# L1_ffn of a decoder kernel: one bank of expert outputs weighed by ScalarE and summed by TensorE, with the shared experts and the routed bias in the same PSUM bank

## The chip, the cores and the metric

One Trainium2 chip, eight cores. Each core runs the same program on its own copy of the data, with its own batch of the eight put first; the cores exchange nothing. The metric is the device time of one execution in microseconds, that of the slowest core.

## The reference, cut to what matters

The whole is a decoder of four layers with 256 tokens and 128 features for each of 8 batches: attention, cross-attention and a feed-forward part in turn, each behind a layer norm and added to x. What is changed lies in the feed-forward part of layer 1, a mixture of 16 routed and 2 shared experts, each one 128x128 matrix:

```python
def _L1_ffn_ref(u, centroids, expert_biases, Wr, br, Ws, bs):
    TOP_K = 2
    N_s = Ws.shape[0]                                   # 2
    raw_scores = jnp.einsum('bsd,ed->bse', u, centroids)
    s = jax.nn.softmax(raw_scores + expert_biases, axis=-1)
    topk_vals, topk_idx = jax.lax.top_k(s, TOP_K)
    g_topk = jnp.sum(jax.nn.one_hot(topk_idx, N_r, dtype=s.dtype) * topk_vals[..., None], axis=-2)
    xe = jnp.einsum('bsd,eod->bseo', u, Wr) + br
    routed = jnp.einsum('bse,bseo->bso', g_topk, xe)
    shared = (jnp.einsum('bsd,eod->bso', u, Ws) + jnp.sum(bs, axis=0)) / N_s
    return u + routed + shared
# ...
x = x + _L1_ffn_ref(_layernorm(x, axis=-1), ...)
```

So for every token the outputs of all 16 experts are computed, weighed with g_topk (14 of 16 weights are zero) and added to x + u, with the weighed biases br, the mean of the two shared experts and the mean of their biases bs.

## The kernel before

Each core holds its 256 tokens as T = 2 tiles of 128 tokens (t = 0 and 1), all in SBUF, and goes through the layers one after another. Each layer is one block: every engine has a queue of its own, the engines meet at semaphores, and at the end of a block all of them meet at a barrier. In the trace the barrier shows as a wait on the queue of the line that opens or closes a block (L1614 here, L1896 for the layer before). Nothing schedules the instructions: each engine runs its own in the order in which the code stands.

`l1_mixture` (L1591 to L1709) works like this. VectorE makes the norm (`norm_scales`, `normalise`: L107 to L120), TensorE transposes the rows h into hT, ScalarE copies hT to SBUF, and TensorE multiplies it with the router's matrix. VectorE takes the logits (L1344), and `Router.vector` makes the softmax with one exponential on ScalarE (L1663), the two largest of 16 and a dense table of weights, `router.weights`, 128 x 2 x 16, the same tile as `scores`.

Meanwhile TensorE computes the experts. `quad(q)` (L1632) multiplies tile t with four experts at once (128x512, one whole PSUM bank). There are QUADS = 4 quads of WIDE = 4 experts for each of the two tiles, and HELD = 3 quads have banks: quad q of tile t lies in bank (2q + t) mod 6, so quad 3 takes the banks of quad 0 and waits until VectorE has read them (L1653). A matmul of 32-bit data shows as two records in the trace. The shared experts (L1640) go to half of bank 6, the routed bias (weights transposed at L1647, copied by ScalarE at L1665, multiplied with `ybias` at L1651) to the other half. Bank 7 has the transposes. After its work TensorE runs dummy matmuls on zeros, `hold` (L140), which write nothing that is used.

VectorE does the mixture itself. `own` and `tail` count its steps on semaphores. For each quad, expert and tile one instruction adds weight times output to `acc` (L1690, 32 of them); each waits for the step before the last, that is for its own tile's previous addition:

```python
dve.wait_ge(acc_step, own.n - T + 1)
own.done(dve.scalar_tensor_tensor(acc[:, t, :], quad_ps(q, t)[:, e * P:(e + 1) * P], router.weights[:, t, n:n + 1],
                                  acc[:, t, :], ALU.mult, ALU.add))
```

Then it adds the shared experts (L1696), the shared biases (L1699) and the routed bias (L1702), two instructions each, copies acc to x (L1705) and takes the statistics for the next norm (L1708). The next layer is L2_attn (`head_attention`), which begins with the norm on VectorE (L107) and matmuls of constants on TensorE (L775). The experts' weights come by DMA in four parts for each layer, all issued from SP ahead of the cross-attention of layer 1 (L2304).

## Time and profile before

| what | us |
| --- | --- |
| median of 3 runs without the profiler | 401.99 (401.67 to 403.95) |
| the profiled execution, its own time | 404.03 |
| its span, from the first to the last instruction of the slowest core | 402.2 |
| spans of the eight cores | 392.4 to 402.2 |

The profiled execution is one more run, with the hardware profiler on. All durations below are from it. Times in the rows count from the start of the core's span. PE is TensorE, PEld its weight loads, DVE VectorE, ACT ScalarE, POOL GpSimd, SP SyncE. Rows of a timeline give the start, the busy time, engine, line and operation, the tiles written and read, how many instructions are merged in the row, and in brackets the idle time just before it and what ended it. "DVEq" and "PEq" are the sequencers of these engines.

### The profile page before, as it was taken

The numbers are of one execution on the slowest core, as the hardware profiler recorded it, in microseconds if no ns is written. First come the engines' busy times: TensorE is split into PE (matmuls) and PEld (weight loads), VectorE is DVE, ScalarE is ACT, GpSimd is POOL, SyncE is SP. The second block draws the span as 40 slices with busy tenths as digits, with TensorE's granted clock in tenths as the row PEclk, the third lists the DMA queues.
The fourth block names the chain that finished last, engine by engine and source line by source line (L and its number), as shares of the span: only waits on it lengthen the run. The fifth ranks groups of instructions, "written<-read, shape, count | busy, mean of one in ns | idle before, by whom it ended". The sixth has DMA issues, their size and how long they took to land. (4 is left out here: it accounts for less than half of the span.)

```text
span 402.2 us, 6945 instructions; the slowest of 8 cores (392.4 to 402.2 us)
## 1 busy us (share of the span) xinstructions
PE 331.7 (82%) x2541; PEld 215.6 (54%) x2541; DVE 200.9 (50%) x674; ACT 132.7 (33%) x298; POOL 50.3 (13%) x74
## 2 busy tenths in 40 slices
PE   0799998879458899879769778999986878878997
PEld 0577786447214555435324435787853445525886
DVE  3837656665974671548681435742137354125123
ACT  2256653745202105210115224232111722243550
POOL 2402021200000210000010100008913000100000
PEclk9999999996885999989998999999999999689999
DMA  7990000000000000299000000069519000000200
GB/s 178 281 320 4 2 2 2 2 0 2 0 2 1 0 3 2 45 311 369 7 2 2 0 2 1 6 126 203 92 47 359 12 2 2 0 2 1 107 0 13
DMA packets 11506, 25.26 MB, mean 63 GB/s; under 512 B 968, under 2 KB 8400, under 8 KB 10192
## 3 DMA queue, kind: packets, MB, share of 16 engines
q1 hardware_dynamic: 11472, 24.82, 21.7%
q8 instruction: 20, 0.33, 0.3%
q14 instruction: 14, 0.11, 0.1%
HBM read 24.61 MB, written 0.20 MB: 62 GB/s over the span
## 5 line engine op out<-in xcount | busy, mean ns | idle before, releaser
L140 PE MATMUL psum<-still 128*128 128x512 bf16 x195 | 55.2, 417 | 10.0 <-PEq L249 4.8
L140 PEld LDWEIGHTS psum<-still 128*128 128x128 bf16 x195 | 19.5, 106 | 33.6 <-issue 19.3
L1506 PE MATMUL psum<-L_ffn_hT,experts_L_ffn 128*128 128x256 f32 x128 | 29.4, 381 | 0.6 <-DVE L_ffn_hidden L1569 0.6
L1506 PEld LDWEIGHTS psum<-L_ffn_hT,experts_L_ffn 128*128 128x128 f32 x128 | 23.6, 190 | 5.2 <-issue 1.5
L1013 DVE TENSOR_REDUCE L_attn_nmax<-psum 128x16 f32<-128x2048 f32 x9 | 20.4, 2288 | 6.6 <-PE psum L784 3.6
L1458 POOL TENSOR_TENSOR L_ffn_hidden<-L_ffn_hidden,L_ffn_spread 128x512 f32<-128x512 f32 x16 | 19.8, 1273 | 27.1 <-DVE L_ffn_hidden L1569 26.8
L958 ACT ACTIVATE L_attn_p<-psum 128x1024 f32<-128x1024 f32 x18 | 17.4, 1021 | 12.2 <-PE psum L807 12.2
L1569 DVE TENSOR_TENSOR L_ffn_hidden<-L_ffn_gate,psum 128x512 f32<-128x512 f32 x17 | 11.7, 688 | 19.5 <-ACT L_ffn_gate L1538 19.5
L582 DVE TENSOR_TENSOR l0a_sT<-psum,w_consts 128x1024 f32<-128x1024 f32 x16 | 18.8, 1219 | 3.3 <-PE psum L292 3.3
L1538 ACT ACTIVATE L_ffn_gate<-psum 128x512 f32<-128x512 f32 x17 | 10.2, 598 | 24.8 <-PE psum L1506 24.8
L128 DVE TENSOR_TENSOR x<-x,psum 128x256 f32<-128x256 f32 (+1 forms) x9 | 4.8, 538 | 26.0 <-PE psum L1525 11.3
L1832 ACT ACTIVATE L_ffn_hidden<-psum,w_L_ffn 128x256 f32<-128x256 f32 x32 | 13.1, 476 | 10.0 <-PE psum L1780 9.9
L1780 PE MATMUL psum<-L_ffn_hT,experts_L_ffn 128*128 128x256 f32 x64 | 16.1, 384 | 0.0
L1789 PE MATMUL psum<-L_ffn_hidden,experts_L_ffn 128*128 128x256 f32 x64 | 15.6, 379 | 0.0
L1494 PE MATMUL psum<-L_ffn_hidden,experts_L_ffn 128*128 128x256 f32 x64 | 14.7, 381 | 0.3 <-POOL L_ffn_hidden L1458 0.3
L1494 PEld LDWEIGHTS psum<-L_ffn_hidden,experts_L_ffn 128*128 128x128 f32 x64 | 12.1, 190 | 2.4 <-POOL L_ffn_hidden L1458 0.8
L799 PE MATMUL psum<-L_attn_qz,L_attn_kT 32*128 32x512 f32 x72 | 11.2, 690 | 2.3 <-ACT L_attn_mz L954 2.3
L1789 PEld LDWEIGHTS psum<-L_ffn_hidden,experts_L_ffn 128*128 128x128 f32 x64 | 12.2, 190 | 1.7
L1780 PEld LDWEIGHTS psum<-L_ffn_hT,experts_L_ffn 128*128 128x128 f32 x64 | 11.9, 190 | 1.8 <-issue 0.2
L301 PE MATMUL psum<-w_ident,l0a_h 128*128 128x128 f32 x16 | 4.0, 336 | 9.7 <-ACT l0a_h L451 9.7
L779 PE MATMUL psum<-L_attn_kz,L_attn_qT 32*128 32x512 f32 x72 | 9.7, 627 | 1.3 <-ACT v L952 1.3
L1260 DVE TENSOR_REDUCE L_xattn_nmax<-psum 128x32 f32<-128x2048 f32 x2 | 4.6, 2292 | 12.1 <-PE psum L1176 12.1
(458 smaller groups left out, 626.6 us busy)
## 6 DMA issues: line engine op xcount, KB each, us to landing
experts_L_ffn<-in_L_ffn_experts SPq DMA_DIRECT2D x4, 1536.0 KB, 16.9
L_ffn_spread<-scratch SPq DMA_DIRECT2D x8, 512.0 KB, 14.3
experts_L_ffn<-in_L_ffn_experts SPq DMA_DIRECT2D x4, 1024.0 KB, 10.7
w_L_attn<-in_L_attn SPq DMA_DIRECT2D x1, 1360.5 KB, 9.9
x<-in_x SPq DMA_DIRECT2D x4, 256.0 KB, 6.3
experts_L_ffn<-in_L_ffn_experts SPq DMA_DIRECT2D x4, 256.0 KB, 5.9
L_ffn_spread<-scratch SPq DMA_DIRECT2D x1, 1024.0 KB, 4.2
w_L_xattn<-in_L_xattn SPq DMA_DIRECT2D x1, 833.0 KB, 16.9
```

The lines of the kernel that those rows point to most:

```text
L140: pe.matmul(net.psum[:, bank, :], net.still[:, 0:P], net.still[:], start=True, stop=True)
L582: dve.tensor_tensor(sT[:, t].rearrange("p (a c) s -> p a c s", c=2), scores(t), tril_kq.unsqueeze(1).unsqueeze(1).to_broadcast([P, 4, 2, P ...
L799: pe.matmul(ps[:, bank + i, :], kT[lane(i), keys], qz[lane(i), :, queries], start=not masked, stop=False)
L958: act.activation(p[:, i // 2, 8 * (i % 2):8 * (i % 2) + 8, :], ps[:, bank:bank + 2, :].rearrange("p a (h s) -> p (a h) s", s=P), ACT.Exp, ...
L1013: dve.tensor_reduce(nmax[:, n, :], ps[:, bank:bank + 4, :].rearrange("p a (h s) -> p (a h) s", s=P), X, ALU.max, negate=True).then_inc(s1_ ...
L1458: pool.tensor_tensor(hidden[:, n % RING], hidden[:, n % RING], spread[:, u:u + PAIR, :], ALU.mult).then_inc(hidden_ready, 1)
L1494: last = pe.matmul(y_ps, piece(n, j, parts - 1), hidden[:, n % RING, j, :], start=not started, stop=(n == steps - 1 and j == PAIR - 1))
L1506: last = pe.matmul(up_ps(n, i)[:, j * S:(j + 1) * S], piece(n, j, i), hT[:], start=True, stop=True)
L1569: dve.tensor_tensor(hidden[:, n % RING].rearrange("p j s -> p (j s)"), gate[:, n % 2].rearrange("p j s -> p (j s)"), up_ps(n, 1), ALU.mult ...
L1780: last = pe.matmul(up_ps(n)[:, j * S:(j + 1) * S], experts[:, PAIR * n + j, 0:P], hT[:], start=True, stop=True)
L1789: last = pe.matmul(y_ps(e), experts[:, PAIR * n + j, P:2 * P], hidden[:, n % RING, j, :], start=(first and j == 0), stop=(final and j == P ...
L1832: last = act.activation(hidden[:, n % RING, j, :], up_ps(n)[:, j * S:(j + 1) * S], ACT.Gelu, bias=w["b1"][:, PAIR * n + j:PAIR * n + j + 1])
```

## The change

Quad 1 of tile 1 (COPIED = 1, four of the 32 weighted outputs) is no longer added by VectorE. VectorE doubles its four weights (`twice`), ScalarE multiplies the four outputs with them into `product` in SBUF, and TensorE adds these with identity matmuls to bank 6. There they meet the shared experts and the routed bias, in one accumulation for each tile (`mix_ps`); the weights wT are doubled by ScalarE as well, as everything in the bank is halved at the end. VectorE adds the shared biases ahead of the router and closes with one pair of instructions that halve bank 6, add acc and write x directly. `written[t]` keeps the step that last wrote acc of tile t, so that each addition waits for just that. On TensorE quad 3 moves ahead of the transposes of the weights, and the dummies at the end go from 14 to 6.

```diff
@@ -1596,17 +1596,20 @@
     ps, ident = net.psum, net.ident
     QUADS = E // WIDE
     HELD = 3
+    COPIED = 1
     with layer(nc, net, name) as (sem, sb):
         router = Router(name, w, E, 2, 0, None, sem, sb)
         h, hT = sb("h", [P, T, P]), sb("hT", [P, S])
         wT = sb("wT", [E, S])
         acc = sb("acc", [P, T, P])
         bias = sb("bias", [P, P])
+        twice, product = sb("twice", [P, WIDE]), sb("product", [P, WIDE, P])
+        doubled, product_ready, mix_psum = sem("doubled"), sem("product_ready"), sem("mix_psum")
         norm_step, h_ready, hT_psum, hT_ready = sem("norm_step"), sem("h_ready"), sem("hT_psum"), sem("hT_ready")
-        quad_psum, shared_psum, wT_psum, wT_ready, bias_psum = sem("quad_psum"), sem("shared_psum"), sem("wT_psum"), sem("wT_ready"), sem("bias_psum")
+        quad_psum, wT_psum, wT_ready = sem("quad_psum"), sem("wT_psum"), sem("wT_ready")
         acc_step, tail_step = sem("acc_step"), sem("tail_step")
         hT_ps, logits_ps, wT_ps = ps[:, 7, 0:S], ps[:, 7, S:S + T * E], ps[0:E, 7, 0:S]
-        shared_ps, bias_ps = ps[:, 6, 0:S], ps[:, 6, S:2 * S]
+        mix_ps = ps[:, 6, 0:P], ps[:, 6, P:S]
 
         def quad_ps(q, t):
             return ps[:, (2 * q + t) % (2 * HELD), :]
@@ -1637,22 +1640,23 @@
 
                 for t in range(T):
                     for n in range(N_SHARED):
-                        last = pe.matmul(shared_ps[:, t * P:(t + 1) * P], hT[:, t * P:(t + 1) * P], w["shared"][:, n * P:(n + 1) * P],
-                                         start=(n == 0), stop=(n == N_SHARED - 1))
-                last.then_inc(shared_psum, 1)
+                        pe.matmul(mix_ps[t], hT[:, t * P:(t + 1) * P], w["shared"][:, n * P:(n + 1) * P], start=(t == 0 and n == 0), stop=False)
                 for q in range(HELD):
                     quad(q)
+                pe.wait_ge(acc_step, T * (2 + WIDE))
+                quad(HELD)
                 pe.wait_ge(router.routed, 1)
                 for t in range(T):
                     last = pe.matmul(wT_ps[:, t * P:(t + 1) * P], router.weights[:, t, :], ident, start=True, stop=True)
                 last.then_inc(wT_psum, 1)
                 pe.wait_ge(wT_ready, 1)
                 for t in range(T):
-                    last = pe.matmul(bias_ps[:, t * P:(t + 1) * P], wT[:, t * P:(t + 1) * P], w["ybias"], start=True, stop=True)
-                last.then_inc(bias_psum, 1)
-                pe.wait_ge(acc_step, T * (1 + WIDE))
-                quad(HELD)
-                hold(pe, net, 7, 14)
+                    pe.matmul(mix_ps[t], wT[:, t * P:(t + 1) * P], w["ybias"], start=False, stop=False)
+                for e in range(WIDE):
+                    pe.wait_ge(product_ready, e + 1)
+                    last = pe.matmul(mix_ps[1], ident, product[:, e, :], start=False, stop=(e == WIDE - 1))
+                last.then_inc(mix_psum, 1)
+                hold(pe, net, 7, 6)
 
             @block.scalar
             def _(act):
@@ -1661,8 +1665,12 @@
                 act.wait_ge(router.raw_ready, 1)
                 act.wait_ge(router.shifted, 1)
                 act.activation(router.scores[:], router.raw[:], ACT.Exp).then_inc(router.scored, 1)
+                act.wait_ge(doubled, 1)
+                act.wait_ge(quad_psum, T * (COPIED + 1))
+                for e in range(WIDE):
+                    act.activation(product[:, e, :], quad_ps(COPIED, 1)[:, e * P:(e + 1) * P], ACT.Copy, scale=twice[:, e:e + 1]).then_inc(product_ready, 1)
                 act.wait_ge(wT_psum, 1)
-                act.copy(wT[:], wT_ps).then_inc(wT_ready, 1)
+                act.mul(wT[:], wT_ps, float(N_SHARED)).then_inc(wT_ready, 1)
 
             @block.vector
             def _(dve):
@@ -1671,40 +1679,39 @@
                 dve.wait_ge(norm_step, NORM_STEPS)
                 dve.wait_ge(router.set_up, 2)
                 normalise(dve, net, 0, h, h_ready)
-                own = Steps(dve, acc_step, 0, T * (E + 4))
-                tail = Steps(dve, tail_step, 0, 2 + T)
+                own = Steps(dve, acc_step, 0, T * (2 + E) - WIDE)
+                tail = Steps(dve, tail_step, 0, 1 + 2 * T)
+                written = [0, 0]
                 dve.wait_ge(h_ready, T)
                 for t in range(T):
                     own.done(dve.tensor_tensor(acc[:, t, :], h[:, t, :], net.x[:, t, :], ALU.add))
                 tail.done(dve.tensor_tensor(bias[:], w["bs"][:, 0:P], w["bs"][:, P:2 * P], ALU.add))
+                tail.settle()
+                own.settle()
+                for t in range(T):
+                    own.done(dve.scalar_tensor_tensor(acc[:, t, :], bias[:], 1.0 / N_SHARED, acc[:, t, :], ALU.mult, ALU.add))
+                    written[t] = own.n
                 router.gather(dve, 0, logits_ps.rearrange("p (t e) -> p t e", t=T))
                 router.vector(dve)
                 dve.wait_ge(router.routed, 1)
+                dve.tensor_scalar(twice[:], router.weights[:, 1, WIDE * COPIED:WIDE * (COPIED + 1)], float(N_SHARED), None, ALU.mult).then_inc(doubled, 1)
                 for q in range(QUADS):
                     for e in range(WIDE):
-                        for t in range(T):
+                        for t in range(1 if q == COPIED else T):
                             if e == 0:
                                 dve.wait_ge(quad_psum, T * q + t + 1)
                             n = q * WIDE + e
-                            dve.wait_ge(acc_step, own.n - T + 1)
+                            dve.wait_ge(acc_step, written[t])
                             own.done(dve.scalar_tensor_tensor(acc[:, t, :], quad_ps(q, t)[:, e * P:(e + 1) * P], router.weights[:, t, n:n + 1],
                                                               acc[:, t, :], ALU.mult, ALU.add))
-                dve.wait_ge(shared_psum, 1)
-                dve.wait_ge(bias_psum, 1)
+                            written[t] = own.n
+                own.close()
+                dve.wait_ge(mix_psum, 1)
+                own.settle()
                 for t in range(T):
-                    dve.wait_ge(acc_step, own.n - T + 1)
-                    own.done(dve.scalar_tensor_tensor(acc[:, t, :], shared_ps[:, t * P:(t + 1) * P], 1.0 / N_SHARED, acc[:, t, :], ALU.mult, ALU.add))
+                    tail.done(dve.scalar_tensor_tensor(net.x[:, t, :], mix_ps[t], 1.0 / N_SHARED, acc[:, t, :], ALU.mult, ALU.add))
                 for t in range(T):
-                    dve.wait_ge(acc_step, own.n - T + 1)
-                    own.done(dve.scalar_tensor_tensor(acc[:, t, :], bias[:], 1.0 / N_SHARED, acc[:, t, :], ALU.mult, ALU.add))
-                for t in range(T):
-                    dve.wait_ge(acc_step, own.n - T + 1)
-                    own.done(dve.tensor_tensor(acc[:, t, :], bias_ps[:, t * P:(t + 1) * P], acc[:, t, :], ALU.add))
-                own.settle()
-                own.close()
-                tail.done(dve.tensor_copy(net.x[:, 0:T, :], acc[:]))
-                tail.settle()
-                for t in range(T):
+                    dve.wait_ge(tail_step, 2 + t)
                     tail.done(dve.bn_stats(net.stats[:, t, :], net.x[:, t, :]))
                 tail.close()
```

The order of the instructions on VectorE, from the rows of h to the next layer. Before:

```order
L1678 TENSOR_TENSOR L_ffn_acc<-L_ffn_h,x 128x128 x2
L1679 TENSOR_TENSOR L_ffn_bias<-w_L_ffn 128x128
L1344 TENSOR_TENSOR L_ffn_raw<-psum,w_L_ffn 128x32
...
L1395 TENSOR_TENSOR L_ffn_scores<-L_ffn_raw,L_ffn_seen 128x32
L1690 SCALAR_TENSOR_TENSOR L_ffn_acc<-psum,L_ffn_scores,L_ffn_acc 128x128 x32
L1696 SCALAR_TENSOR_TENSOR L_ffn_acc<-psum,L_ffn_acc 128x128 x2
L1699 SCALAR_TENSOR_TENSOR L_ffn_acc<-L_ffn_bias,L_ffn_acc 128x128 x2
L1702 TENSOR_TENSOR L_ffn_acc<-psum,L_ffn_acc 128x128 x2
L1705 COPY x<-L_ffn_acc 128x256
L1708 BN_STATS stats<-x 128x6 x2
```

And now:

```order
L1687 TENSOR_TENSOR L_ffn_acc<-L_ffn_h,x 128x128 x2
L1688 TENSOR_TENSOR L_ffn_bias<-w_L_ffn 128x128
L1692 SCALAR_TENSOR_TENSOR L_ffn_acc<-L_ffn_bias,L_ffn_acc 128x128 x2
L1344 TENSOR_TENSOR L_ffn_raw<-psum,w_L_ffn 128x32
...
L1395 TENSOR_TENSOR L_ffn_scores<-L_ffn_raw,L_ffn_seen 128x32
L1697 TENSOR_SCALAR L_ffn_twice<-L_ffn_scores 128x4
L1705 SCALAR_TENSOR_TENSOR L_ffn_acc<-psum,L_ffn_scores,L_ffn_acc 128x128 x28
L1712 SCALAR_TENSOR_TENSOR x<-psum,L_ffn_acc 128x128 x2
L1715 BN_STATS stats<-x 128x6 x2
```

The pair with the shared biases stands ahead of the router, four weighted additions are gone, and of the seven instructions between the last of them and the statistics two are left.

The order on TensorE, from the shared experts (`w_L_ffn`) through the quads (`experts_L_ffn`), the transposed weights, the routed bias and the dummies (`still`) to the next layer's constants (`late_keys`). Before:

```order
L1640 MATMUL psum<-w_L_ffn,L_ffn_hT 128x128 x4
L1636 MATMUL psum<-experts_L_ffn,L_ffn_hT 128x512 x6
L1647 MATMUL psum<-w_ident,L_ffn_scores 16x128 x2
L1651 MATMUL psum<-w_L_ffn,L_ffn_wT 128x128 x2
L1636 MATMUL psum<-experts_L_ffn,L_ffn_hT 128x512 x2
L140 MATMUL psum<-still 128x512 x14
L1614 UNCONDITIONAL_BRANCH
L770 UNCONDITIONAL_BRANCH
L775 MATMUL psum<-late_keys,ident_bf 128x512 x4
```

And now:

```order
L1643 MATMUL psum<-w_L_ffn,L_ffn_hT 128x128 x4
L1639 MATMUL psum<-experts_L_ffn,L_ffn_hT 128x512 x8
L1650 MATMUL psum<-w_ident,L_ffn_scores 16x128 x2
L1654 MATMUL psum<-w_L_ffn,L_ffn_wT 128x128 x2
L1657 MATMUL psum<-L_ffn_product,w_ident 128x128 x4
L140 MATMUL psum<-still 128x512 x6
L1617 UNCONDITIONAL_BRANCH
L770 UNCONDITIONAL_BRANCH
L775 MATMUL psum<-late_keys,ident_bf 128x512 x4
```

The last two quad matmuls stand ahead of the weights, and four identity matmuls with the products stand in place of eight of the dummies. On ScalarE four activations that write `product` stand between the exponential and the transposed weights.

## Rows read from the trace of the kernel before

**Rows 1.** The page: span, engines, and the first step of the chain of waits.

```profile
span 402.2 us, 6945 instructions; the slowest of 8 cores (392.4 to 402.2 us)
PE 331.7 (82%) x2541; PEld 215.6 (54%) x2541; DVE 200.9 (50%) x674; ACT 132.7 (33%) x298; POOL 50.3 (13%) x74
364.27 0.04 issue
```

**Rows 2.** Cores: span and mean granted TensorE clock, the two slowest.

```profile
core 0: 402.2 us, clock 0.949
core 5: 399.6 us, clock 0.949
```

**Rows 3.** Timeline of VectorE, core 0, from the biases to the next layer.

```profile
180.54 0.29 DVE L1679 TENSOR_TENSOR L_ffn_bias<-w_L_ffn 128x128 f32<-128x128 f32 x1
181.77 0.19 DVE L1344 TENSOR_TENSOR L_ffn_raw<-psum,w_L_ffn 128x32 f32<-128x32 f32 x1 [0.94 <-PE psum L1629]
...
185.01 2.42 DVE L1690 SCALAR_TENSOR_TENSOR L_ffn_acc<-psum,L_ffn_scores,L_ffn_acc 128x128 f32<-128x128 f32 x9 [0.26 <-DVEq L1408]
187.65 6.04 DVE L1690 SCALAR_TENSOR_TENSOR L_ffn_acc<-psum,L_ffn_scores,L_ffn_acc 128x128 f32<-128x128 f32 x23 [0.22 <-DVE L_ffn_acc L1690]
193.60 0.48 DVE L1696 SCALAR_TENSOR_TENSOR L_ffn_acc<-psum,L_ffn_acc 128x128 f32<-128x128 f32 x2
193.99 0.48 DVE L1699 SCALAR_TENSOR_TENSOR L_ffn_acc<-L_ffn_bias,L_ffn_acc 128x128 f32<-128x128 f32 x2
...
194.91 0.29 DVE L1705 COPY x<-L_ffn_acc 128x256 f32<-128x256 f32 x1
195.24 0.49 DVE L1708 BATCH_NORM_STATS2 stats<-x 128x6 f32<-128x128 f32 x2
196.11 0.25 DVE L107 BATCH_NORM_AGGREGATE moments<-stats 128x2 f32<-128x6 f32 x2 [0.39 <-PEq L1614]
```

**Rows 4.** Timeline of TensorE, core 0, from the shared experts to the next layer.

```profile
181.58 1.14 PE L1640 MATMUL psum<-w_L_ffn,L_ffn_hT 128*128 128x128 f32 x8
182.55 5.32 PE L1636 MATMUL psum<-experts_L_ffn,L_ffn_hT 128*128 128x512 f32 x12
187.80 0.61 PE L1647 MATMUL psum<-w_ident,L_ffn_scores 128*16 128x128 f32 x4
188.86 0.71 PE L1651 MATMUL psum<-w_L_ffn,L_ffn_wT 16*128 16x128 f32 x4 [0.45 <-ACT L_ffn_wT L1665]
189.50 1.98 PE L1636 MATMUL psum<-experts_L_ffn,L_ffn_hT 128*128 128x512 f32 x4
191.32 3.19 PE L140 MATMUL psum<-still 128*128 128x512 bf16 x14
196.11 1.02 PE L775 MATMUL psum<-late_keys,ident_bf 128*128 128x512 bf16 x4 [1.61 <-PEq L1614]
```

**Rows 5.** Timeline of ScalarE, core 0, the copy of the transposed weights.

```profile
188.44 0.36 ACT L1665 COPY L_ffn_wT<-psum 16x256 f32<-16x256 f32 x1 [5.71 <-PE psum L1647]
```

**Rows 6.** Timeline of VectorE in the layer before, two instructions, the second reading the first.

```profile
171.29 0.29 DVE L2032 TENSOR_SCALAR L_xattn_s<-psum 128x128 f32<-128x128 f32 x1 [1.65 <-PE psum L1934]
171.62 0.29 DVE L2034 TENSOR_REDUCE L_xattn_nmax<-L_xattn_s 128x2 f32<-128x128 f32 x1
```

**Rows 7.** Groups of VectorE in 177 to 196 us: count, busy us, mean ns.

```profile
L1690 DVE SCALAR_TENSOR_TENSOR L_ffn_acc<-psum,L_ffn_scores,L_ffn_acc 128x128 f32<-128x128 f32 x32 | 8.5, 343 | 0.5 <-DVEq L1408 0.3 <-DVE L_ffn_acc L1690 0.2
...
L107 DVE BATCH_NORM_AGGREGATE moments<-stats 128x2 f32<-128x6 f32 x2 | 0.2, 165 | 1.1 <-PEq L1896 1.1
```

**Rows 8.** Groups of ScalarE by form, whole span: count, busy us, mean ns, idle.

```profile
L950 ACT ACTIVATE L_attn_kz<-L_attn_kT,w_consts 128x256 f32<-128x256 f32 x7 | 3.1, 501 | 2.6 <-DVE L_attn_kT L988 2.5
...
L486 ACT ACTIVATE l0a_Wo<-w_L_attn 128x128 f32<-128x128 f32 x1 | 0.4, 388 | 0.0
```

**Rows 9.** Windows, core 0: length, busy us by engine, granted clock, DMA share, GB/s.

```profile
177.00:182.40 5.40, 4.73 (x23) 2.69 (x24) 3.42 (x18) 0.37 (x1) 0.18 (x2) 0.81 0.96 330
...
187.90:193.40 5.50, 5.05 (x22) 2.46 (x22) 5.50 (x23) 0.36 (x1) 0.00 (x0) 1.00 0.58 245
```

## The prediction

> **What bounds the kernel now.** I read the page first, then the chain of waits, then the timeline of one engine at a time for the edited layer. The page shows TensorE busy for 82% of the span [rows 1], but that is a mean over layers with different limits, and much of it is the dummy matmuls on `still`. The chain that ended last can be followed back only to 364.27 us, and its steps lie in the last layer [rows 1]; it says nothing of L1_ffn. All cores run the same program without exchanging anything; core 0 ends last at 402.2 us and the next one is at 399.6 [rows 2].
>
> So the stage is read from its own timelines. VectorE [rows 3] adds the router bias at 181.77 after 0.94 us of idleness, finishes routing, starts the mixture at 185.01, and from there to 195.73 (195.24 + 0.49) shows just one gap, of 0.22 us. Its order is 32 weighted additions, three pairs of small additions (193.60, 193.99 and a third pair like them), a copy and two statistics. Then the barrier between layers follows, and both VectorE and TensorE start the next layer at 196.11 [rows 3, 4]. TensorE had ended its last dummy at 191.32 + 3.19 = 194.51 and waited 1.61 us for that barrier [rows 4]; ScalarE's only work in this stretch is a 0.36 us copy [rows 5]. VectorE sets this stage, so the change is priced on VectorE, with TensorE as the one that could overtake it.
>
> **What the durations are.** One weighted addition is 343 ns long on average [rows 7], but the next starts sooner: nine of them take 2.42 us, so the pitch is (2.42 − 0.34)/8 = 0.26 us, and the later 23 give (6.04 − 0.34)/22 = 0.26 [rows 3]. That pitch holds because two chains (t = 0 and t = 1) alternate: each addition waits for the one before the last, which is over after 0.34. An instruction that waits for its immediate predecessor starts 0.04 us behind its end: the reduction at 171.62 behind a 0.29 us instruction at 171.29 [rows 6]. The small additions have a pitch of 0.20 (two pairs start 0.39 apart) and take 0.28 each (0.48 for a pair less one pitch) [rows 3].
>
> **The change, part by part, on VectorE.**
> Quad 1 loses the additions of t = 1. Before: 8 × 0.26 = 2.07 us from its first addition to quad 2. After: four additions of t = 0, each waiting for the one just before it, so 0.34 + 0.04 = 0.38 us each, 1.53 us with the step into quad 2. Saved: 0.54. No row has four such additions chained; the bounds are the alternating pitch (0.26, saving 1.03) and the chained pitch, whose waits are the kind that rows 6 show. I take the chained one.
> The new `twice` is one 128x4 instruction ahead of the mixture. Small independent instructions of 165 ns come two in 0.25 us [rows 3, 7], a pitch of 0.09; bounds 0 to 0.20 (if the next waited for its end). I take 0.10 lost.
> The tail. Before: from the start of the last weighted addition (193.34, one pitch ahead of 193.60) to the end of the statistics, 195.73, is 2.39 us. After: the last addition is now waited for (0.38), then two final additions with pitch 0.20 that write x themselves, so the first statistic starts 0.40 after the first of them, the second 0.20 later and takes 0.28: 0.38 + 0.40 + 0.20 + 0.28 = 1.26. Saved: 1.13.
> The shared-bias additions now stand ahead of the router. They cost two more instructions: bias ends at 180.54 + 0.29 = 180.83, the settle adds 0.04, the pair 0.48, so they end near 181.35, and the logits come at 181.77 [rows 3]. The 0.94 us of waiting hides them with 0.4 to spare; without that cover they would cost 0.5.
> Sum: 0.54 − 0.10 + 1.13 = 1.57 us less before the barrier. What is late next there is checked below.
>
> One page of the Trainium skill says otherwise about the chained additions. The profile's row for dependent instructions has one starting after its predecessor's end [rows 6], against 0.26 for the alternating ones [rows 3]. The Trainium skill, page "VectorE: DVE Perf Modes", section "The DRAIN you can't avoid", says that a next instruction cannot start before the pipe is empty whether or not a semaphore stands between, so that waits between chained instructions cost nothing extra. By that rule the four additions would keep the pitch of 0.26, which is rival 2 below; by the rows they don't, and the rows of this case differ from it by 0.12 us an addition.
>
> **TensorE.** It must have the shared sum, the routed bias and the four products in bank 6 when VectorE asks. Quad 2's matmuls end with the next instruction at 187.80 [rows 4]. Quad 3 now comes directly behind; its wait is for quad 0's additions, over at 185.11 + 7 × 0.26 + 0.34 = 187.27, so it costs nothing (if that cover were gone, everything behind it on TensorE would slip by the same amount). Its weights were asked for with the others and quads 0 to 2 did not wait [rows 4]. Four records at (187.80 − 182.55)/12 = 0.44 us: quad 3 ends its issue at 189.55. The transposes of the weights started 0.64 ahead of ScalarE's copy (187.80 to 188.44) [rows 4, 5]: ScalarE starts at 190.19. The copy is now an activation with a factor; 0.36 before, at most 0.50 for a 128x256 one [rows 5, 8], I take 0.42, and 0.06 to TensorE: 190.67. The two bias matmuls take 0.64 (188.86 to 189.50): 191.31. The four identity matmuls are shaped like the shared ones, 8 records in 0.97 (181.58 to 182.55), plus 0.17 of tail: bank 6 is complete at about 192.45 [rows 4]. VectorE asks at 185.01 + 0.10 + 8 × 0.26 + 1.53 + 15 × 0.26 + 0.22 + 0.38 = about 193.2. Slack just under 0.8 us.
> The six dummies then take 6 × 0.22 = 1.3 us (14 took 3.19 [rows 4]) and end at 193.9, ahead of VectorE's end near 194.1, and TensorE idles less before the next layer than the 1.61 us of now, so I expect no colder clock there. In this stretch the granted clock is 1.00, that is 2.4 GHz, where the layer's start had 0.81 [rows 9].
>
> **ScalarE.** The four products start when both the doubled weights (185.2) and the fourth quad matmul (182.55 + 8 × 0.44 + 0.17 = 186.2) are there. A 128x128 activation takes 388 ns, and 501 ns is a 128x256 one with a per-partition factor [rows 8]; four lie between 1.1 and 2.0 us and end by 188.2, three microseconds before TensorE wants them. Cost nothing. They read another bank than the additions at that time. What is queued behind them on ScalarE is only the wT activation, whose input comes at 190.2.
>
> **Against the clock of the runs.** The profiled execution took 404.03 us around a span of 402.2, and 404.03 − 1.57 = 402.5. The median of the unprofiled runs is 401.99, 2.04 lower, and the same 1.6 from it gives 400.4. All eight cores should lose the same, as later layers are bound by their own chains.
>
> **Rivals.**
> 1. Forecast as above: 400.4 us.
> 2. The chain is free: chained additions keep 0.26. For it: it is the same instruction with the same data path. Against: rows 6. Gain 1.57 + 4 × 0.12 = 2.05, time 399.9.
> 3. TensorE becomes the bound by a little: the wT round trip and eight records now stand behind quad 3, where only dummies stood. For it: slack is only 0.8 us. Against: no clock or DMA trouble in this stretch. If bank 6 came 1.6 us later than reckoned, half of the gain would go: 401.2.
> 4. Slower: the same TensorE queue at its lower clock level. The quad 3, transpose, bias and product records (1.74 + 0.64 + 0.64 + 1.14 = 4.2 us) would double, bank 6 would be complete at 196.6 and the final pair start 3.4 us late: 401.99 − 1.6 + 3.4 = 403.8. It decides against the change from 2.4 us of lateness on. Against it: the granted clock is 1.00 there, and dummies and quads keep the array occupied up to it.
> 5. The gain does not arrive: something other than VectorE holds the barrier or a later layer gives the time back: 402.0. For it: the span differs by 10 us between cores that run the same program, so later layers have their own waits. Against: VectorE and TensorE leave that barrier at one moment, 0.38 us behind VectorE's end.
>
> **How the numbers follow.** Chances: forecast 0.74, rival 2 0.07, rival 3 0.09, rival 4 0.04, rival 5 0.06. The forecast's own bounds are 1.3 (the 0.22 gap grows or `twice` costs 0.20) to 2.1 us of gain. The runs shown spread from 401.67 to 403.95, wider than the whole effect, so the range reaches from 399.1 to 402.4; it takes in rivals 2, 3 and 5 and leaves out rival 4. A difference of 1% (4.0 us) is what a measurement of this kernel can tell from no change. None of the cases reaches it: rival 4 is the nearest, at +1.8. I give 0.02 to each side for what I have not seen and 0.96 to within 1%.
>
> **What would show it.** In the new trace VectorE's weighted additions number 28, in three pieces with the middle four about 0.38 apart; from the end of routing to the last statistic takes about 9.1 us where it took 10.7; the final pair waits for its predecessor, not for TensorE; both engines start the next layer 1.6 us sooner, counted from the router. The forecast is wrong if the final pair's releaser is a TensorE product (rivals 3, 4), if quad 1's four stand 0.26 apart (rival 2), if the router's first instruction starts later behind the logits, or if the next layer's first matmuls are slower.

## The result, and the profile after

The median went from 402.97 us (four runs, 401.67 to 418.9) to 419.22 us (four runs, 412.34 to 440.99). The forecast was 400.4 us, range 399.1 to 402.4.

In most runs of either kernel on these chips, some neighbouring pairs of cores spend 160 us at a granted clock of 0.81 and end about 16 us late, and one core is enough to set the time. The profiled execution of before, on which the prediction rested, had no such core, and the times of the three runs beside it, 401.67 to 403.95 us, leave no room for one (the shortest run on record that had one took 410.25); the fourth run of before, 418.9 us, was not among them.

The ratio on record is 1.026, 95% interval 1.018 to 1.035: slower, though not surely by 2%. It sets the three short runs of before against two of the changed kernel, 412.34 and 413.8 us, each with four cores at 0.81. So it measures a clock that one side had and the other had not. What the edit does has to be read elsewhere.

The cores of the changed kernel's profiled execution, which took 412.34 us (span, mean granted TensorE clock; compare [rows 2]):

```profile
core 0: 410.6 us, clock 0.873
core 1: 408.6 us, clock 0.881
core 2: 395.1 us, clock 0.947
core 3: 399.4 us, clock 0.935
core 4: 398.8 us, clock 0.949
core 5: 396.4 us, clock 0.935
core 6: 407.9 us, clock 0.885
core 7: 407.1 us, clock 0.891
```

Two classes of core run the same program: 395 to 399 us at a clock of 0.935 to 0.949, and 407 to 411 us at 0.873 to 0.891. The windows of core 6 show where the lower mean comes from (stretch and length; busy time and count of TensorE, its weight loads, VectorE, ScalarE, GpSimd; granted clock; DMA share; GB/s):

```profile
136.00:144.00 8.00, 8.00 (x91) 4.23 (x90) 2.93 (x2) 0.00 (x0) 0.73 (x1) 0.77 0.00 0
144.00:180.00 36.00, 31.35 (x347) 17.70 (x345) 14.21 (x47) 9.03 (x16) 0.46 (x3) 0.81 0.30 83
180.00:200.00 20.00, 18.48 (x66) 9.12 (x64) 14.86 (x67) 2.12 (x7) 0.00 (x0) 0.81 0.63 221
200.00:280.00 80.00, 72.22 (x441) 45.23 (x442) 34.73 (x109) 25.18 (x43) 7.31 (x12) 0.81 0.17 32
280.00:288.00 8.00, 8.00 (x32) 6.68 (x31) 1.80 (x3) 1.65 (x3) 7.71 (x8) 0.81 1.13 202
288.00:296.00 8.00, 8.00 (x38) 7.00 (x38) 1.63 (x3) 1.19 (x2) 8.00 (x7) 0.99 0.13 24
```

The same stretch of core 4, which stayed out of it:

```profile
144.00:180.00 36.00, 30.13 (x386) 17.04 (x384) 16.36 (x49) 9.03 (x16) 0.47 (x3) 0.95 0.27 91
180.00:200.00 20.00, 17.57 (x76) 9.46 (x75) 15.29 (x68) 4.03 (x12) 0.00 (x0) 1.00 0.57 206
200.00:280.00 80.00, 69.06 (x468) 45.62 (x474) 36.32 (x110) 25.52 (x41) 13.92 (x18) 0.98 0.27 50
```

On core 6 the clock is 0.81 from before 144 to 288 us. Windows of 1 us put the first fall at 128.4 us, with a spell at 0.50 from about 133 to 137, and the return to 1.00 at 288.6. The fall lies some 50 us before the edited layer, where both kernels issue the same instructions. On cores 0 and 1 it came at about 180 us, in the quads of the edited layer, and the clock returned at 340. That left two theories: the stretch belongs to the chip and comes whatever the kernel (A), or the change brings it on (B).

The edited layer is read on core 5, at clock 1.00 as core 0 of before was. VectorE's timeline (start, length, engine, line, operation; in brackets the idle time ahead and its releaser), against [rows 3]:

```profile
177.96 0.19 DVE L1344 TENSOR_TENSOR L_ffn_raw<-psum,w_L_ffn 128x32 f32<-128x32 f32 x1 [0.35 <-PE psum L1632]
...
181.09 0.17 DVE L1697 TENSOR_SCALAR L_ffn_twice<-L_ffn_scores 128x4 f32<-128x4 f32 x1
181.20 7.90 DVE L1705 SCALAR_TENSOR_TENSOR L_ffn_acc<-psum,L_ffn_scores,L_ffn_acc 128x128 f32<-128x128 f32 x28
189.22 0.49 DVE L1712 SCALAR_TENSOR_TENSOR x<-psum,L_ffn_acc 128x128 f32<-128x128 f32 x2
189.62 0.47 DVE L1715 BATCH_NORM_STATS2 stats<-x 128x6 f32<-128x128 f32 x2
190.49 0.25 DVE L107 BATCH_NORM_AGGREGATE moments<-stats 128x2 f32<-128x6 f32 x2 [0.39 <-PEq L1617]
```

From the router's first instruction to the next layer's first it takes 190.49 − 177.96 = 12.53 us; before, 196.11 − 181.77 = 14.34 [rows 3]. All eight cores of before have 14.34, cores 2 to 5 of after 12.52 or 12.53: 1.82 us less where 1.57 was forecast. Cores 6 and 7, at 0.81, take 14.73, and cores 0 and 1, whose clock fell inside the layer, 13.76. The 28 additions stand in one piece, and the final pair has no waiting time named. TensorE of the same core, against [rows 4]:

```profile
178.75 7.03 PE L1639 MATMUL psum<-experts_L_ffn,L_ffn_hT 128*128 128x512 f32 x16
185.71 0.61 PE L1650 MATMUL psum<-w_ident,L_ffn_scores 128*16 128x128 f32 x4
186.78 0.71 PE L1654 MATMUL psum<-w_L_ffn,L_ffn_wT 16*128 16x128 f32 x4 [0.46 <-ACT L_ffn_wT L1673]
187.42 1.16 PE L1657 MATMUL psum<-L_ffn_product,w_ident 128*128 128x128 f32 x8
188.42 1.46 PE L140 MATMUL psum<-still 128*128 128x512 bf16 x6
190.49 1.02 PE L775 MATMUL psum<-late_keys,ident_bf 128*128 128x512 bf16 x4 [0.61 <-PEq L1617]
```

Bank 6 is complete at 187.42 + 1.16 = 188.58, and VectorE asks at 189.22: 0.64 us of slack. On core 6, at 0.81, that slack is gone (VectorE):

```profile
194.93 0.49 DVE L1712 SCALAR_TENSOR_TENSOR x<-psum,L_ffn_acc 128x128 f32<-128x128 f32 x2 [1.29 <-PE psum L1657]
195.34 0.47 DVE L1715 BATCH_NORM_STATS2 stats<-x 128x6 f32<-128x128 f32 x2
196.88 0.25 DVE L107 BATCH_NORM_AGGREGATE moments<-stats 128x2 f32<-128x6 f32 x2 [1.07 <-PEq L1617]
```

The final pair waits 1.29 us for TensorE's products, and the six dummies hold the barrier to 1.07 us behind the statistics where 0.39 was usual. Whether before does better at that clock, its own trace could not say.

### The profile page after: what moved, and what is told of

It reads as the page before. It is cut to its first block and busy times, and to the rows that moved or that the text cites. A ratio compares the mean times of both kernels' runs of the same rounds, so it can differ in the third digit from the quotient of the medians.

```text
span 410.6 us, 6945 instructions; the slowest of 8 cores (395.1 to 410.6 us)
## 1 busy us (share of the span) xinstructions
PE 350.7 (85%) x2541; PEld 225.3 (55%) x2541; DVE 199.8 (49%) x668; ACT 133.6 (33%) x302; POOL 50.4 (12%) x74
## 5 line engine op out<-in xcount | busy, mean ns | idle before, releaser
L140 PE MATMUL psum<-still 128*128 128x512 bf16 x187 | 60.0, 460 | 9.2 <-PEq L249 4.8
L140 PEld LDWEIGHTS psum<-still 128*128 128x128 bf16 x187 | 20.4, 115 | 35.8 <-issue 29.2
L1506 PE MATMUL psum<-L_ffn_hT,experts_L_ffn 128*128 128x256 f32 x128 | 34.9, 437 | 0.0
L1506 PEld LDWEIGHTS psum<-L_ffn_hT,experts_L_ffn 128*128 128x128 f32 x128 | 28.4, 222 | 5.3 <-issue 0.2
L582 DVE TENSOR_TENSOR l0a_sT<-psum,w_consts 128x1024 f32<-128x1024 f32 x16 | 18.8, 1217 | 3.3 <-PE psum L292 3.3
L1494 PE MATMUL psum<-L_ffn_hidden,experts_L_ffn 128*128 128x256 f32 x64 | 17.7, 436 | 0.0
L1787 PE MATMUL psum<-L_ffn_hT,experts_L_ffn 128*128 128x256 f32 x64 | 16.1, 384 | 0.0
L1494 PEld LDWEIGHTS psum<-L_ffn_hidden,experts_L_ffn 128*128 128x128 f32 x64 | 14.2, 223 | 2.7 <-issue 0.2
L1796 PE MATMUL psum<-L_ffn_hidden,experts_L_ffn 128*128 128x256 f32 x64 | 15.6, 379 | 0.0
L799 PE MATMUL psum<-L_attn_qz,L_attn_kT 32*128 32x512 f32 x72 | 12.2, 751 | 2.3 <-ACT L_attn_mz L954 2.3
L1796 PEld LDWEIGHTS psum<-L_ffn_hidden,experts_L_ffn 128*128 128x128 f32 x64 | 12.2, 190 | 1.7
L1787 PEld LDWEIGHTS psum<-L_ffn_hT,experts_L_ffn 128*128 128x128 f32 x64 | 11.9, 190 | 1.8 <-issue 0.2
L779 PE MATMUL psum<-L_attn_kz,L_attn_qT 32*128 32x512 f32 x72 | 10.9, 701 | 0.7 <-ACT v L952 0.7
L763 POOL TENSOR_TENSOR L_attn_qz<-L_attn_qT,w_consts 128x1024 f32<-128x1024 f32 x3 | 5.7, 1894 | 45.2 <-DVE L_attn_kz L1009 45.2
```

Of the source, the lines that this page charges most:

```text
L140: pe.matmul(net.psum[:, bank, :], net.still[:, 0:P], net.still[:], start=True, stop=True)
L582: dve.tensor_tensor(sT[:, t].rearrange("p (a c) s -> p a c s", c=2), scores(t), tril_kq.unsqueeze(1).unsqueeze(1).to_broadcast([P, 4, 2, P ...
L799: pe.matmul(ps[:, bank + i, :], kT[lane(i), keys], qz[lane(i), :, queries], start=not masked, stop=False)
L1494: last = pe.matmul(y_ps, piece(n, j, parts - 1), hidden[:, n % RING, j, :], start=not started, stop=(n == steps - 1 and j == PAIR - 1))
L1506: last = pe.matmul(up_ps(n, i)[:, j * S:(j + 1) * S], piece(n, j, i), hT[:], start=True, stop=True)
L1787: last = pe.matmul(up_ps(n)[:, j * S:(j + 1) * S], experts[:, PAIR * n + j, 0:P], hT[:], start=True, stop=True)
```

## The experiments

### Whose stretch is it: both kernels again

`e1_before_again` is the kernel before unchanged, `e2_after_again` the changed one, in five rounds on one chip, with eleven more runs of before between them.

> The kernel before, unchanged, taken as if it were a new one. Theory A (the long stretch of granted clock 0.81 on some pairs of cores comes from the chip, whatever the kernel): about as many of its executions as of the changed kernel's have cores whose mean clock is under 0.90, each of these cores 10 to 20 us longer, and cores without it stand at 392 to 402 us. Theory B (the change brings the stretch on): at most one of six executions has such cores, and the time stays at 402 +- 1 us.

> The changed kernel, unchanged, beside the kernel before on one chip. Theory A: executions without a stretch at 0.81 turn up, at 400 to 401 us (about 1.8 us below before), and the share with the stretch is that of the kernel before. Theory B: five or more of six executions have cores under a mean clock of 0.90 again, and the median is 412 to 420 us.

Measured: before 415.35 us (11 runs, 403.83 to 428.44) and again 416.57 (6 runs, 415.18 to 423.6); after 416.86 (6 runs, 410.25 to 422.92). The two cannot be told apart. Of the 17 runs of before one, 403.83 us, had no core in the stretch, of the six of after none. So the undisturbed runs of after at 400 to 401 us that theory A expected did not turn up, and what theory B expected of after did come; but before did the same, and that decides. All eight cores of the profiled `e1_before_again` were in the stretch; the first, the shortest and the longest of them:

```profile
core 0: 410.9 us, clock 0.888
...
core 4: 408.0 us, clock 0.888
...
core 7: 421.8 us, clock 0.848
```

Counting a pair of cores as in the stretch where both show a mean clock under 0.925, it was 24 of 44 pairs and 16 of 24 for before, 15 of 24 for after, and 8 of 20 for after in the session of the result. B wanted it rare in before: B falls. On two more chips before ran at 413.53 us with 10 of 28 pairs in the stretch (seven runs beside `e5_small_before`) and at 414.98 with 16 of 28 (seven runs beside `e12_best`).

The traces say more of the stretch than the means. Over the six profiled executions that have it, of before, after and the variants below, it came and went on 26 cores. By windows of 1 us, it begins on 24 of them between 128 and 134 us, while TensorE does the matmuls of L857 to L862, which stand in an attention layer further ahead and are the same in all these kernels. On core 6 of after, where the clock fell at 128.4 us:

```profile
127.89 2.29 PE L857 MATMUL psum<-L_attn_low,w_L_attn 64*128 64x256 f32 x16
```

On all 26 the clock is back at 1.00 after 159.9 to 160.9 us, also on cores 0 and 1 of after, where the stretch began 50 us later (180.4 to 340.5 on core 0). This too speaks for A.

Whether the layer's 1.82 us reach the end of the program is not shown. On this chip cores outside the stretch have a mean span of 396.76 us in before (56 cores) and 395.83 in after (18 cores), 0.9 ± 0.9 less (standard error). With the cores of the result's session after has 395.46, but before alone differs by as much from chip to chip (395.35 and 395.23 on the two others). From the next layer's first instruction to the end of the span, undisturbed cores of the two first traces take 201.1 to 206.1 us in before and 203.6 to 206.0 in after: nothing is seen to give the gain back, and 1.8 us would not be seen in that spread. Inside the stretch the mean spans are 412.28 and 412.96 against 413.19: no difference that these runs can show.

Now the layer at 0.81 can be compared. VectorE of before, core 0 of `e1_before_again`:

```profile
184.02 0.19 DVE L1344 TENSOR_TENSOR L_ffn_raw<-psum,w_L_ffn 128x32 f32<-128x32 f32 x1 [1.88 <-PE psum L1629]
...
187.26 2.42 DVE L1690 SCALAR_TENSOR_TENSOR L_ffn_acc<-psum,L_ffn_scores,L_ffn_acc 128x128 f32<-128x128 f32 x9 [0.26 <-PE psum L1636]
189.89 3.97 DVE L1690 SCALAR_TENSOR_TENSOR L_ffn_acc<-psum,L_ffn_scores,L_ffn_acc 128x128 f32<-128x128 f32 x15 [0.21 <-DVE L_ffn_acc L1690]
194.67 0.35 DVE L1690 SCALAR_TENSOR_TENSOR L_ffn_acc<-psum,L_ffn_scores,L_ffn_acc 128x128 f32<-128x128 f32 x1 [0.81 <-PE psum L1636]
195.72 1.90 DVE L1690 SCALAR_TENSOR_TENSOR L_ffn_acc<-psum,L_ffn_scores,L_ffn_acc 128x128 f32<-128x128 f32 x7 [0.70 <-PE psum L1636]
```

Before waits too: 0.81 + 0.70 us for quad 3, which stands behind the weights' round trip. Its layer takes 16.03 us on every core against 14.73 in after, so the change gains 1.30 us at 0.81 and 1.82 at 1.00. It gains at either clock.

### The dummies, and the tail alone

`e3_after_hold14` is the changed kernel with the old number of dummies:

```diff
-                hold(pe, net, 7, 6)
+                hold(pe, net, 7, 14)
```

> The changed kernel with 14 dummies behind the mixture where it has 6. Theory A: no effect on how often the stretch at 0.81 shows; the eight dummies (1.7 us) end about 1.5 us behind VectorE's last statistic (192.4 + 3.2 against 194.1 in the reckoning), so an undisturbed execution is 1 to 1.5 us longer than the changed kernel's, 401 to 402 us. Theory B with the fewer zeros as its cause: the stretch is gone and the time is 401 to 402 us, where the changed kernel has 412 or more.

`e4_tail_alone` has the new tail without the copied quad:

```diff
+    COPIED = -1
...
-                    last = pe.matmul(bias_ps[:, t * P:(t + 1) * P], wT[:, t * P:(t + 1) * P], w["ybias"], start=True, stop=True)
-                last.then_inc(bias_psum, 1)
-                pe.wait_ge(acc_step, T * (1 + WIDE))
+                    last = pe.matmul(mix_ps[t], wT[:, t * P:(t + 1) * P], w["ybias"], start=False, stop=(t == T - 1))
+                last.then_inc(mix_psum, 1)
+                pe.wait_ge(acc_step, T * (2 + WIDE))
                 quad(HELD)
                 hold(pe, net, 7, 14)
```

> The kernel before with the other half of the change alone: shared experts and routed bias in one bank, shared biases ahead of the router, one final pair, 14 dummies, quad 3 where it was; VectorE adds all 32 weighted outputs. Both theories on its layer: from the router's first instruction to the next layer's first on VectorE 14.34 - 1.1 = 13.2 us on a core at full clock. Theory A: undisturbed executions at 400.9 us, the stretch as often as in the others. Theory B: if the copied bank (quad 3 early and products) is what brings the stretch, it is absent here and the median is 400.9; if it comes from the shorter tail, the median is 412 or more.

Measured in whole runs: 417.78 us (8 runs, 413.03 to 440.92) and 418.18 (8 runs, 414.94 to 422.39), nothing to be told from the 415.35 to 416.86 of the others; 19 and 16 of 32 pairs were in the stretch. No execution of either was free of it, so the undisturbed times that both expectations name were not seen. The layer itself repeats within 0.02 us from core to core, so it is the measure:

```
router's first to next layer's first, us   clock 1.00   clock 0.81
before                                     14.34        16.03
e4_tail_alone                              13.16        15.76
e3_after_hold14                            14.05        16.83
after                                      12.52        14.73
```

With 14 dummies the barrier comes 1.92 us behind the statistics (about 1.5 was expected) instead of 0.39, and of the gain of 1.82 only 0.29 is left; at 0.81 the layer is slower than before. So the fewer dummies are a condition of the gain, not an ornament.

The tail alone gives 1.18 at 1.00 (1.1 was expected), 0.27 at 0.81. Two things are mixed into these numbers. Its 32 additions stand in one piece, so the 0.22 us gap of [rows 3], which every core of before has, is gone although the additions are the same; it counts 0.22 of the 1.18. And it has 14 dummies: at 0.81 they hold the barrier to 1.15 us behind the statistics, 0.76 more than the usual 0.39.

### The layer by itself, four times

To take the other layers' waits away, four programs run only this layer, four turns of it between the loads and the store. They differ in the layer alone: that of before, of after, the tail alone, and the copied quad alone (with the old tail of seven instructions). Its core:

```diff
-def l1_mixture(nc, net):
+def l1_mixture(nc, net, turn):
...
+TIMES = 4
...
+        for turn in range(TIMES):
+            l1_mixture(nc, net, turn)
```

and for `e8_small_bank`, on the layer of before:

```diff
+                pe.wait_ge(acc_step, T * (1 + WIDE))
+                quad(HELD)
+                for e in range(WIDE):
+                    pe.wait_ge(product_ready, e + 1)
+                    last = pe.matmul(shared_ps[:, P:2 * P], ident, product[:, e, :], start=False, stop=(e == WIDE - 1))
+                last.then_inc(shared_psum, 1)
...
-                pe.wait_ge(acc_step, T * (1 + WIDE))
-                quad(HELD)
-                hold(pe, net, 7, 14)
+                hold(pe, net, 7, 6)
```

> All layers but L1_ffn are left out; the layer as before stands four times behind one another, between the loads and one store. Theory A (the stretch at 0.81 has to do with the chip and not with the edit): a turn takes 4.5 + 14.34 = 18.8 us from norm to norm at full clock, four turns 75.4 us. With so short a program I expect no stretch of 160 us; where the clock is 0.81 a turn takes 4.6 + 16.0 = 20.7 us. This is the base for the next three.

> The same short program with the changed layer. Theory A: 4 x 1.82 = 7.3 us less than the short program with the layer of before at full clock (a turn 4.5 + 12.52 = 17.0 us); 4 x 1.3 = 5.2 us less where both have 0.81. Theory B (the edit itself makes the clock fall): the granted clock here is lower than in the short program with the layer of before and the gain is under 3 us or a loss.

> The short program with the half of the change that merges the sums and the tail; VectorE keeps all 32 weighted additions, quad 3 stands where it was, 14 dummies. The layer took 13.16 us there in the whole program, so 4 x 1.18 = 4.7 us less than the short program with the layer of before, 2.6 us more than with the whole change.

> The short program with the other half alone: quad 1 of tile 1 through ScalarE and TensorE, quad 3 early, 6 dummies; the tail of seven instructions and the late shared biases stay. Reckoned: 0.54 - 0.10 = 0.44 us a turn from the additions and 0.22 if the gap behind the ninth addition goes with it, 0.64 in all as the whole change less the tail alone gives. So 1.8 to 2.6 us less than the short program with the layer of before. Rival: the two halves need each other (bank 6 complete too late for the longer tail) and the gain is under 1 us.

Measured: before 100.88 us (100.66 to 101.57), after 96.23 (95.73 to 96.4), tail alone 99.66 (99.3 to 101.51), quad alone 98.59 (98.19 to 98.93), four runs each. The change gains 4.65 us in four turns, outside all spread, where 7.3 was expected at full clock and 5.2 at 0.81. The quad alone brought 2.3 (1.8 to 2.6 expected), the tail alone 1.2 where 4.7 was expected. No lower clock was expected in so short a program. The windows of before, core 0:

```profile
44.00:46.00 2.00, 2.00 (x8) 0.74 (x7) 2.00 (x9) 0.00 (x0) 0.00 (x0) 1.00 0.00 0
46.00:48.00 2.00, 1.55 (x8) 0.95 (x7) 2.00 (x9) 0.36 (x1) 0.00 (x0) 0.84 0.00 0
48.00:50.00 2.00, 1.91 (x5) 0.70 (x5) 1.53 (x7) 0.00 (x0) 0.00 (x0) 0.81 0.00 0
50.00:97.00 47.00, 40.79 (x135) 18.51 (x136) 35.16 (x158) 1.93 (x6) 0.37 (x4) 0.81 0.01 4
```

The clock falls at 46 us, in the second turn, and stays at 0.81, here on all eight cores and in all four programs. So each trace holds turns at both clocks. Of core 0, from one turn's first instruction on VectorE to the next's: before 18.24 us at 1.00 and 20.33 at 0.81; after 16.69 and 19.01; tail alone 17.31 and 20.03; quad alone 18.00 and 19.43. At 1.00 the tail is the larger half (0.93) and the quad the smaller (0.24); at 0.81 it is 0.30 against 0.90. VectorE of the tail alone and of the quad alone in a turn at 0.81 (core 0):

```profile
68.08 0.35 DVE L1696 SCALAR_TENSOR_TENSOR L_ffn_acc<-psum,L_ffn_scores,L_ffn_acc 128x128 f32<-128x128 f32 x1 [1.13 <-PE psum L1638]
73.17 0.25 DVE L107 BATCH_NORM_AGGREGATE moments<-stats 128x2 f32<-128x6 f32 x2 [1.15 <-PEq L1616]
```

```profile
71.72 0.49 DVE L1709 SCALAR_TENSOR_TENSOR L_ffn_acc<-psum,L_ffn_acc 128x128 f32<-128x128 f32 x2 [1.12 <-PE psum L1659]
```

The tail alone still waits for quad 3 (1.13 us here and 0.70 once more), which stands behind the weights, and for a barrier that 14 dummies hold. The quad alone waits 0.20 for quad 2, not at all for quad 3, and 1.12 for the routed bias, and it has 6 dummies. So the halves differ in the order on TensorE and in the dummies too, and their shares at 0.81 are not those of the tail and the additions alone. The sum of halves, 1.17 and 1.20, is less than the whole, 1.55 and 1.32. (Without the 0.22 us gap of [rows 3], which the short program of before doesn't have, 1.55 is the 1.57 of the forecast.)

### What calls the stretch, and what the zeros do

`e9_small_nought` is the short program of before, with the quads multiplying a tile of zeros, so the experts' outputs are left out; the instructions are the same:

```diff
-                        rhs = experts[:, WIDE * q:WIDE * (q + 1), :].rearrange("p e o -> p (e o)")
-                        pe.matmul(quad_ps(q, t), hT[:, t * P:(t + 1) * P], rhs, start=True, stop=True).then_inc(quad_psum, 1)
+                        pe.matmul(quad_ps(q, t), hT[:, t * P:(t + 1) * P], net.nought[:], start=True, stop=True).then_inc(quad_psum, 1)
```

> The short program with the layer as before, but the 32 quad matmuls (four turns of eight) multiply with a tile of zeros in place of the experts' weights, so the experts' outputs are left out; instructions, shapes and waits are the same. Theory A1 (the fall to 0.81 is set off by how much TensorE draws, so by the numbers it multiplies): the stretch that began at 46 us in all four short programs is gone or later, the clock is 1.00 throughout and the time falls from 100.9 to about 96.5 us (two turns of 20.3 become 18.2). Theory A2 (it is set off by how busy TensorE is, whatever the numbers): 0.81 from 46 us on and 100.9 us.

Measured 96.3 us (two runs) against 100.88. Three windows of core 0 cover what were turns 1 to 4:

```profile
18.00:36.00 18.00, 15.55 (x61) 7.41 (x61) 15.45 (x71) 2.11 (x4) 0.18 (x2) 1.00 0.00 0
36.00:55.00 19.00, 16.29 (x64) 7.83 (x66) 16.12 (x75) 0.96 (x3) 0.18 (x2) 1.00 0.00 1
55.00:93.00 38.00, 30.64 (x120) 14.72 (x120) 30.50 (x139) 1.92 (x6) 0.37 (x4) 0.99 0.02 5
```

`e10_small_nozeros` is the short changed program without the layer's dummies, ahead of the layer and behind it:

```diff
-                hold(pe, net, 0, 10)
+                pass
...
-                hold(pe, net, 7, 6)
+                pass
```

> The short program with the changed layer and no dummies at all in it (16 a turn less; the 24 ahead of the first turn stay). If the dummies on zeros are what keeps the clock from 1.2 GHz, then stretches at 0.50 appear and the time rises from 96.2 us to over 99. If they do nothing for it, the barrier comes 0.7 us sooner in turns at 0.81 and the time is 94.5 to 96 us. Theory B (fewer zeros bring the stretch at 0.81 on): it begins before 46 us.

Measured 103.68 us (101.93 to 104.58), 7.4 more than with them (`e6_small_after`, on another chip). Its windows of core 0:

```profile
40.00:44.00 4.00, 3.37 (x14) 3.00 (x15) 2.32 (x12) 0.60 (x2) 0.00 (x0) 0.50 0.02 4
...
66.00:70.00 4.00, 4.00 (x8) 1.59 (x8) 3.24 (x12) 1.14 (x4) 0.00 (x0) 0.81 0.00 0
```

Each turn now begins at 0.50 (1.2 GHz), and the 0.81 comes all the same (66 to 70 us). It first comes at 47 to 50 us, no sooner than the 44 to 48 of the programs with dummies. So the dummies keep the clock from 0.50, and having fewer of them is not what brings the 0.81.

### A version for both clocks

At 0.81 the changed layer loses 1.29 us to the products and 0.68 to the dummies. In `e11_small_best` (short) and `e12_best` (the whole program) quad 3 stands between the weights' transposes and the routed bias, so that it covers the round trip, and two dummies are left:

```diff
-                pe.wait_ge(acc_step, T * (2 + WIDE))
-                quad(HELD)
                 pe.wait_ge(router.routed, 1)
                 for t in range(T):
                     last = pe.matmul(wT_ps[:, t * P:(t + 1) * P], router.weights[:, t, :], ident, start=True, stop=True)
                 last.then_inc(wT_psum, 1)
+                pe.wait_ge(acc_step, T * (2 + WIDE))
+                quad(HELD)
                 pe.wait_ge(wT_ready, 1)
...
-                hold(pe, net, 7, 6)
+                hold(pe, net, 7, 2)
```

> The short program with the changed layer, the transposes of the weights issued ahead of quad 3 and 2 dummies at the end for 6. At full clock nothing changes (16.7 us a turn), as VectorE sets the turn. At 0.81, where the final pair waited 1.29 us for the products and the barrier 0.68 us for the dummies, the round trip to ScalarE now lies beside quad 3: the final pair waits about 0.7 and a turn takes 19.0 - 0.6 - 0.7 = 17.7 us. Two and a half such turns: 96.2 - 3.0 = 93 us. Rival: with fewer dummies the clock falls to 0.50 in places and the gain is gone.

> The whole program with the same layer as the short one before (transposes ahead of quad 3, 2 dummies). From the router's first instruction to the next layer: 12.5 us at full clock, 13.5 us at 0.81 (14.34 and 16.03 in the kernel before, 12.52 and 14.73 in the changed one). In all: on cores without a stretch as the changed kernel, on cores with it 1.2 us below it, so 2.5 us below the kernel before on the same chip; executions still spread over more than that, so I expect no clear verdict from the times alone.

Measured: the short program 92.7 us (92.38 to 92.86; 93 was expected), 3.5 less than with the changed layer and 8.2 less than before (both on another chip). In the whole program the layer takes 12.53 us at 1.00 and 13.73 at 0.81 (12.5 and 13.5 were expected), 1.8 and 2.3 less than before. TensorE of its core 6 at 0.81:

```profile
190.56 0.70 PE L1648 MATMUL psum<-w_ident,L_ffn_scores 128*16 128x128 f32 x4
191.19 2.39 PE L1639 MATMUL psum<-experts_L_ffn,L_ffn_hT 128*128 128x512 f32 x4
193.51 0.81 PE L1654 MATMUL psum<-w_L_ffn,L_ffn_wT 16*128 16x128 f32 x4
194.25 1.36 PE L1657 MATMUL psum<-L_ffn_product,w_ident 128*128 128x128 f32 x8
```

And a row of its VectorE:

```profile
193.62 1.90 DVE L1705 SCALAR_TENSOR_TENSOR L_ffn_acc<-psum,L_ffn_scores,L_ffn_acc 128x128 f32<-128x128 f32 x7 [0.70 <-PE psum L1639]
```

No wait for wT is left (it was 0.46 us), nor one of the final pair for the products, and the barrier is back at 0.38 us. In their place the last additions wait 0.70 us for quad 3. The order and the number of dummies were changed together, so their shares of the 1.0 us gained on the changed layer were not measured one by one. The whole program took 415.28 us (4 runs, 413.73 to 417.21) against 414.98 for before on that chip (7 runs, 412.81 to 435.3): no difference that can be measured, as 2 us lie under the stretch's 16. It doesn't beat both kernels by the metric, only in its layer.

## Why the prediction was wrong

**What bounds the layer** was right: VectorE at full clock, with TensorE the one that could overtake it.

**The terms on VectorE** held in mechanism at full clock, with small errors of size that partly cancel. Quad 1: 28 additions in 7.90 us, so 27 steps take 7.56; 23 of them at 0.26 leave 1.58 for the four chained ones, 0.39 each (forecast 0.38). Rival 2, the free chain, is out. `twice` cost nothing (forecast 0.10): the first addition still starts 0.26 us behind the end of the last routing instruction. The 0.22 gap behind the ninth addition, carried over by the forecast, vanished. The edit's parts do not explain it, as it vanished with all 32 additions kept too (`e4_tail_alone`) and the short program of before never had it; its cause stays open, and 0.22 of the measured 1.82 are luck. So is it that the errors of 0.10 and 0.08 nearly cancel in the rest. The final pair starts 0.12 behind its predecessor's end (forecast 0.04), and pair and statistics take 0.87 (forecast 0.88). So 1.57 + 0.10 + 0.22 − 0.08 = 1.81, the measured 1.82. The shared biases ahead of the router were hidden: 0.35 us of waiting was left there.

**A reading of the clock.** The prediction says that the layer's start had 0.81 [rows 9]. That is a mean over two levels, 0.50 and then 1.00, on core 0 of before, and not the third level that came later:

```profile
178.00:179.00 1.00, 1.00 (x4) 0.44 (x3) 0.83 (x6) 0.00 (x0) 0.00 (x0) 0.50 1.00 344
...
181.00:182.00 1.00, 0.89 (x8) 0.89 (x9) 0.20 (x2) 0.06 (x1) 0.00 (x0) 1.00 0.92 356
```

**TensorE and ScalarE** held at full clock: slack 0.64 (forecast just under 0.8), four products in 1.14 us (bounds 1.1 to 2.0), six dummies ended at 189.88, ahead of VectorE's 190.09, and the next layer's first matmuls took the same 1.02.

**The step that failed** is "Against the clock of the runs". It took 401.99 as the level of the kernel and subtracted 1.6. That was the level of three runs without the stretch; on the chip of `e1_before_again` the same kernel runs at 415.35, on two others at 413.53 and 414.98. The error of 18.8 us is of another order than any term of the sum. The claims beside it fell with it: rival 3 was marked down because of "no clock or DMA trouble in this stretch", and rival 4 knew only of TensorE's lower level, 1.2 GHz. The case that came was a third level, 0.81 for 160 us over many layers, in both kernels. Within the layer it did what rival 3 described (1.29 us late for the final pair) and still left a gain of 1.30, since at 0.81 before waits for TensorE too. Rival 5, that a later layer gives the time back, is not ruled out: the gain is measured in the layer, and the spans are too wide to show it.

**The range** rested on the spread of those three runs. With the stretch in the range of either kernel it would have had to reach up to about 418, and then the chance of slower by over 1% could not have been 0.02, whatever the edit does. The chance of "within 1%" described the edit's own effect, which is what e1 and e2 show, and not the comparison of two medians, one of which has the stretch and one mostly not.

**What stays open.** What decides which pairs of cores fall and why the first runs of before had none was not found; the share of pairs varied from 10 of 28 to 16 of 24 in before and from 8 of 20 to 15 of 24 in after. Nor is it shown why the stretch lasts 160 us and what makes it come again, as on cores 6 and 7 of `e1_before_again` from about 350 us to the end of their spans. On cores 0 and 1 of after it began inside the edited layer's quads; up to that moment TensorE had been given the matmuls of before, but whether the edit has any part in it there no run tried.

## What to carry to other kernels

Split the result by core and by granted clock before explaining it: a median of eight-core runs may be set by a clock state worth some nine times the edit, and a few runs without it are no base for a range. Measure a small edit by a stretch that repeats to 0.02 us on every core, and once at each clock, for the engine that sets the layer can change between them (here VectorE at 1.00, TensorE at 0.81). An order of TensorE that puts independent matmuls into a round trip, together with no more dummies than the barrier hides, lost nothing at the full clock here and gained 1.0 us at the lower one.

## What the runs showed of the hardware that was not expected

- A granted clock of 0.81 that comes by pairs of cores, lasts 159.9 to 160.9 us on each of the 26 cores where a whole stretch was profiled, and costs a core about 16 us of 397. In the short program it did not come with the same instructions on zeros: 96.3 us against 100.88.
- In a program of this layer alone all eight cores fell, at 44 to 48 us.
- The dummy matmuls on zeros cannot be spared: without the layer's dummies the short program took 103.68 us instead of 96.23 (on another chip), with the clock at 0.50 at each turn's start.
- Additions on VectorE that alternate between two accumulators start 0.26 us apart, four in a row to the same one 0.39 us apart.
- Four 128x128 activations from PSUM with a per-partition factor take 1.14 us together, less than three of the single durations in [rows 8].
